# Moving the turns of the probabilities, the V product and the exponentials within a slot of an attention kernel

## The diff under test

On TensorE the slot's order becomes: scores of group i, V product of group i-3 (before: of group i-2, at the slot's end), gate, query block, turns of group i-2 and of the expert rows, output of group i-3. On ScalarE the four exponentials of group i-1 run together at the head of slot i, then the copy of oT, a copy for the query, the copy of pT, and another copy for the query. On VectorE the maxima come ahead of the reciprocal; the subtraction for oT_lo, the rows' normalization, the batch's sum and the split of the queries move accordingly. Lines with only "..." leave out bodies that move unchanged, save for the index of the group, and context.

```diff
--- before.py
+++ after.py
@@ -1132,22 +1132,6 @@
                 p = (SLOTS // TPB) * b + k // TPB
                 step, w, j = places(b, k)
                 r = k % 2
-                if step == 1 and live(w, TILES):
-                    gate(w, j)
-                if isinstance(i, int) and i == GROUPS + 1:
-                    dense(0)
-                    dense(1)
-                if live(i - 2, GROUPS):
...
-                    mm.then_inc(m["pT_done"], 1)
                 if live(i, GROUPS):
 
...
@@ -1162,8 +1146,24 @@
                     for h in range(HG):
                         mm = pe.matmul(B_S[r][:, h, :], qT[g % 2][:, h, P * t:P * t + P], batch_keys, start=True, stop=True)
                     mm.then_inc(m["s_done"], 1)
-                if step == 0 and live(w, TILES):
-                    row_turn(w, j)
+                if live(i - 3, GROUPS):
...
+                        mm = pe.matmul(B_O[KVC * odd:KVC * odd + KVC, 0:D], v_cur[:], pT[1 - r][:, odd::2, :],
+                                       start=True, stop=True)
+                    mm.then_inc(m["pv_done"], 1)
+                if step == 1 and live(w, TILES):
+                    gate(w, j)
+                if isinstance(i, int) and i == GROUPS + 1:
+                    dense(0)
                 if step == 2 and live(w, TILES) and gathered(w):
 
                     at_least(pe, "chosen", w + 1)
@@ -1185,8 +1185,20 @@
...
-                if k % SLOTS != 3:
-                    query(b, k)
+                query(b, k)
+                if live(i - 2, GROUPS):
...
+                    mm.then_inc(m["pT_done"], 1)
+                if step == 0 and live(w, TILES):
+                    row_turn(w, j)
                 if live(i - 3, GROUPS):
 
...
@@ -1211,31 +1223,17 @@
                             mm = mm3(pe, y, oT_hi[1 - r][:, q, :], oT_lo[1 - r][:, q, :], wo_hi[:, 2 * gp + q, :],
                                      wo_lo[:, 2 * gp + q, :], start=False, stop=last)
                     mm.then_inc(m["y_done"], 1)
+                if isinstance(i, int) and i == GROUPS + 1:
+                    dense(1)
                 if isinstance(i, int) and i == GROUPS + 2:
                     dense(2)
                     dense(3)
                     first_turns()
-                if k % SLOTS == 3:
-                    query(b, k)
                 if piece_of(i - 2, B - 1):
                     at_least(pe, "pT_sb", i - 1)
...
-                if live(i - 2, GROUPS):
...
-                    mm.then_inc(m["pv_done"], 1)
 
...
@@ -1306,11 +1304,21 @@
                 r = k % 2
                 if isinstance(i, int) and i == -4:
...
-                if k % TPB == 0 and live(p + 1, QUADS):
-                    nope((k // TPB + 1) % 2, p + 1, 1)
                 if live(i - 1, GROUPS):
+
+                    at_least(act, "score_max", 2 * i - 1)
+                    at_least(act, "pT_done", i - 2)
+                    at_least(act, "recip_done", i - 2)
+                    exps(i - 1, 1 - r, 0)
                     at_least(act, "score_max", 2 * i)
                     exps(i - 1, 1 - r, 1).then_inc(m["exp_done"], 1)
+                if live(i - 3, GROUPS):
+                    at_least(act, "pv_done", i - 2)
+                    at_least(act, "y_done", i - 4)
+                    cols = oT[1 - r][:] if plain(i - 3) else oT_hi[1 - r][:]
+                    act.copy(cols, B_O[:, 0:D].rearrange("p (q n) -> p q n", q=2)).then_inc(m["oT_done"], 1)
+                if k % TPB and live(p + 2, QUADS):
+                    nope((k // TPB) % 2, p + 2, 0)
                 if live(i - 2, GROUPS):
                     at_least(act, "pT_done", i - 1)
                     at_least(act, "pv_done", i - 3)
@@ -1319,14 +1327,8 @@
...
-                if live(i, GROUPS):
-
-                    at_least(act, "score_max", 2 * i + 1)
-                    at_least(act, "pT_done", i - 1)
-                    at_least(act, "recip_done", i - 1)
-                    exps(i, r, 0)
                 if k % TPB and live(p + 2, QUADS):
-                    nope((k // TPB) % 2, p + 2, 0)
+                    nope((k // TPB) % 2, p + 2, 1)
...
@@ -1339,11 +1341,6 @@
...
-                if live(i - 2, GROUPS):
-                    at_least(act, "pv_done", i - 1)
-                    at_least(act, "y_done", i - 3)
-                    cols = oT[r][:] if plain(i - 2) else oT_hi[r][:]
-                    act.copy(cols, B_O[:, 0:D].rearrange("p (q n) -> p q n", q=2)).then_inc(m["oT_done"], 1)
                 if piece_of(i - 12, FOLDS) and i < 2 * SLOTS:
...
                 at_least(dve, "y_done", SLOTS * (bb + 1))
                 x2 = x_all[:, bass.ds(TPB * bb, TPB), :]
                 dve.tensor_tensor(x2, B_Y.rearrange("p (a d) -> p a d", a=TPB), x2, ALU.add).then_inc(m["x2_done"], 1)
+
+            def batch_moments(bb):
+
                 at_least(dve, "x2_done", bb + 1)
                 carry_wait()
                 for a in range(TPB):
@@ -1639,26 +1639,11 @@
...
-                if kn == 3 and live(nb + 1, B):
...
-                    dve.tensor_tensor(qc_lo[:], q, qc_hi[:].bitcast(F32), ALU.subtract).then_inc(m["qc_split"], 1)
-                if step == 1 and live(w, TILES) and not (isinstance(i, int) and i >= GROUPS):
-                    choose(w, [0, 1])
-                if live(i - 3, GROUPS) and not plain(i - 3):
...
+                if kn == 3 and live(nb - 1, B):
+                    batch_sum(nb - 1)
                 if t == 0 and live(p + 2, QUADS):
 
                     into = (k // TPB) % 2
@@ -1672,19 +1657,6 @@
                     dve.tensor_tensor(rope_s[:], a[:, ::-1, :], ropeT[:, 1:3, :], ALU.mult).then_inc(m["rope_parts"], 1)
...
-                if live(i - 1, GROUPS):
...
-                if (k - 2) % SLOTS == 0 and live(bv, B):
...
-                if step == 0 and live(w, TILES):
-                    row_low(w, j)
                 if live(i, GROUPS):
...
@@ -1697,14 +1669,46 @@
                                                      ALU.add, ALU.min, nmax[r][:, h:h + 1])
                         if h % 2:
                             e.then_inc(m["score_max"], 1)
+                if live(i - 1, GROUPS):
+                    at_least(dve, "exp_done", i)
+                    at_least(dve, "prob_normed", i - 2)
+                    dve.reciprocal(prec[1 - r][:], psum_h[1 - r][:]).then_inc(m["recip_done"], 1)
+                if step == 1 and live(w, TILES) and not (isinstance(i, int) and i >= GROUPS):
+                    choose(w, [0, 1])
+                if step == 0 and live(w, TILES):
+                    bw = b + (k // GPT - 3) // 2
+                    normal_rows(bw, (k // GPT - 1) % 2, w, bw)
+                if live(i - 3, GROUPS) and not plain(i - 3):
+                    at_least(dve, "oT_done", i - 2)
+                    at_least(dve, "y_done", i - 4)
+                    dve.tensor_tensor(oT_lo[1 - r][:], B_O[:, 0:D].rearrange("p (q n) -> p q n", q=2),
+                                      oT_hi[1 - r][:].bitcast(F32), ALU.subtract).then_inc(m["oT_lo_done"], 1)
                 if step == 1 and live(w, TILES) and not (isinstance(i, int) and i >= GROUPS):
                     choose(w, [2, 3, 4])
-                if kn == 2 and live(nb - 1, B):
-                    batch_sum(nb - 1)
-                if (kn == 3 or isinstance(i, int) and i == GROUPS + 2) and live(nb - 1, B):
+                if step == 0 and live(w, TILES):
+                    row_low(w, j)
+                if (k - 2) % SLOTS == 0 and live(bv, B):
...
+                if kn == 3 and live(nb - 1, B):
+                    batch_moments(nb - 1)
                     batch_spread(nb - 1)
...
+                if (kn == 2 or isinstance(i, int) and i == -SLOTS + 3) and live(nb + 1, B):
...
                 if isinstance(i, int) and i == -5:
...
@@ -1736,8 +1740,6 @@
                     dve.tensor_tensor(place_i[j][:, 0:1], place_sum[:], place_hi[:], ALU.subtract)
...
-                if step == 3 and live(w + 1, TILES):
-                    normal_rows(nb - 1, (k // GPT) % 2, w + 1, b + (k // GPT - 2) // 2)
                 if isinstance(i, int) and i == GROUPS:
...
@@ -1745,6 +1747,9 @@
...
                 if isinstance(i, int) and i == GROUPS + 2:
+                    batch_sum(nb - 1)
+                    batch_moments(nb - 1)
+                    batch_spread(nb - 1)
                     prepare(0)
                     prepare(1)
                     normal_rows(B - 1, 0, NS + 1, len(range(0, NS, 2)))
```

More of the change, by code:

```diff
@@ L1164, in slot @@
                     mm.then_inc(m["s_done"], 1)
-                if step == 0 and live(w, TILES):
-                    row_turn(w, j)
+                if live(i - 3, GROUPS):
+                    if (k - 3) % SLOTS == 0:
+                        at_least(pe, "v_ready", b + (k - 3) // SLOTS + 1)
+                    at_least(pe, "pT_sb", i - 2)
+                    at_least(pe, "oT_done", i - 3)
+                    if not plain(i - 4):
```

(53 more changed lines are left out.)

## The computation

```python
scores = (einsum('bhqd,bkhd->bhqk', q_nope, k_nope) + einsum('bhqr,bkr->bhqk', q_rope, k_rope)) * scale
good = (k_ids <= qs) & (k_ids >= qs - LOOKBACK)
scores = where(good[:, None, :, :], scores, NEG)
attn = softmax(scores, axis=-1)
out = einsum('bhqk,bkhd->bqhd', attn, v).reshape(b, lq, H * HD)
x = x + out @ W_o
...
gate_logits = einsum('nsd,de->nse', layernorm(x), gate_w) + gate_b
_, top_idx = top_k(gate_logits, 2)
all_out = relu(einsum('nsd,edo->nseo', layernorm(x), expert_w) + expert_b)
x = x + take_along_axis(all_out, top_idx[..., None], axis=2).mean(axis=2)
```

## Where the time went without the edit

| what | us |
|---|---|
| time before, median of 3 | 398.65 (397.29 to 399.25) |
| the profiled execution's own time | 397.97 |
| its span in the trace | 396.0 |
| TensorE matmul busy | 333.5 (84%) |
| VectorE busy | 274.9 (69%) |
| ScalarE busy | 247.5 (63%) |
| GpSimd busy | 227.8 (58%) |

### One profiled run, no edit

The page is one execution under the profiler, slowest core; times in us unless marked ns, Lnnn a source line. Parts: engine busy times, 40 slices in busy tenths (PEclk is TensorE's granted clock), DMA queues, the critical chain, the costliest instruction groups (busy, mean ns, idle before and its releaser), DMA issues.

```text
span 396.0 us, 9935 instructions
## 1 busy us (share of the span) xinstructions
PE 333.5 (84%) x2451; PEld 277.1 (70%) x2451; DVE 274.9 (69%) x1299; ACT 247.5 (63%) x843; POOL 227.8 (58%) x287
## 2 busy tenths in 40 slices
PE   0868999999879898988989898898988988799870
PEld 0656778777667777776777777777766767799750
DVE  2164878577688767778876877887677668756266
ACT  1232866888876777677677767767778635456440
POOL 4067646466975757576576757657655414677700
PEclk9999899999999999999999999999999999999995
DMA  8962711126121212132121213212221025566178
GB/s 288 343 250 83 266 55 55 55 71 171 55 81 56 81 61 99 53 103 83 53 80 67 92 53 106 80 53 80 80 82 54 2 68 156 173 198 190 50 256 293
DMA packets 28788, 45.29 MB, mean 114 GB/s; under 512 B 4428, under 2 KB 20191, under 8 KB 28112
## 3 DMA queue, kind: packets, MB, share of 16 engines
q1 hardware_dynamic: 25104, 37.30, 28.8%
q0 software_dynamic: 2960, 6.94, 4.9%
q10 hardware_dynamic: 688, 0.64, 0.6%
HBM read 26.46 MB, written 19.30 MB: 116 GB/s over the span
## 4 chain that ended last, share of the span: by engine, by line
issue 26%; PE 24%; POOL 23%; DVE 14%; DMA 5%; ACT 4%; POOLq 2%; DVEq 1%; ACTq 0%
POOL prob L1401 9%; PE psum L1163 4%; POOL slots L1421 4%; PE psum L681 3%; PE psum L1149 3%; PE psum L683 3%; PE psum L682 3%; DMA wcat<-in_w_kvc 2%; DVE nsc L1696 2%; POOL rope_c L1396 2%; DMA halves<-jout,jidx 2%; ACT prob L1257 2%; DVE x_all L1577 2%; POOL m_after L1378 1%; POOL mask L1386 1%
## 5 line engine op out<-in xcount | busy, mean ns | idle before, releaser
L1257 ACT ACTIVATE prob<-nsc,nmax 128x128 f32<-128x128 f32 x256 | 100.7, 395 | 62.7 <-DVE nmax L1696 62.7
L1401 POOL TENSOR_TENSOR prob<-prob,prec 128x512 f32<-128x512 f32 x64 | 67.2, 1050 | 27.3 <-DVE prec L1678 27.1
L1396 POOL TENSOR_TENSOR rope_c<-rope_c,rope_s 128x512 f32<-128x512 f32 x32 | 42.0, 1313 | 58.4 <-DVE rope_s L1672 58.3
L1696 DVE CUSTOM_DVE_ANT_0 nsc<-psum,mask 128x128 f32<-128x128 f32 x256 | 58.7, 285 | 18.7 <-PE psum L1163 13.3
L1163 PE MATMUL psum<-kT_all,qT 128*128 (+1 forms) x512 | 67.7, 275 | 1.2 <-DMA qT<-turned 1.2
L1163 PEld LDWEIGHTS psum<-kT_all,qT 128*128 128x128 f32 x512 | 62.2, 192 | 1.4 <-DMA qT<-turned 1.4
L1149 PE MATMUL psum<-ident,prob 128*128 128x128 f32 x256 | 41.8, 286 | 22.3 <-POOL prob L1401 22.3
L1149 PEld LDWEIGHTS psum<-ident,prob 128*128 128x128 f32 x256 | 26.9, 140 | 44.2 <-POOL prob L1401 36.3
L1257 ACT ACTIVATION_READ_ACCUMULATOR prob<-nsc,nmax 128x1 f32 x256 | 48.2, 188 | 0.0
L681 PE MATMUL psum<-qc_hi,wq_hi 96*128 96x256 f32 x128 | 41.6, 325 | 2.2 <-ACT qT L1300 0.9
L1443 POOL DMA_INDIRECT halves<-jout,jidx x33 | 32.8, 994 | 17.0 <-issue 6.8
(11 more groups left out here) (204 smaller groups left out, 821.1 us busy)
## 6 DMA issues: line engine op xcount, KB each, us to landing
turned<-rope_c SPq DMA_DIRECT2D x32, 256.0 KB, 2.0
qT<-turned SPq DMA_DIRECT2D x64, 128.0 KB, 2.4
wanted<-slots SPq DMA_DIRECT2D x33, 129.0 KB, 2.4
wo_raw<-in_w_o SPq DMA_DIRECT2D x2, 1024.0 KB, 15.9
we_raw<-in_expert_w SPq DMA_DIRECT2D x1, 2048.0 KB, 7.8
half<-halves SPq DMA_DIRECT2D x4, 512.0 KB, 7.1
x_all<-in_x SPq DMA_DIRECT2D x2, 640.0 KB, 18.4
slots<-pad_row SPq DMA_DIRECT2D x8, 129.0 KB, 3.7
```

Source lines behind the costliest of these rows:

```text
L1257: e = act.activation(prob[r][:, h, :], nsc[r][:, h, :], ACT.Exp, bias=nmax[r][:, h:h + 1], scale=-1.0, accum_out=psum_h[r][:, h:h + 1])
L1396: pool.tensor_tensor(into[:], into[:], rope_s[:], ALU.add).then_inc(m["rope_joined"], 1)
L1401: pool.tensor_tensor(p[:], p[:], prec[1 - r][:, :].unsqueeze(2).to_broadcast([P, HG, P]), ALU.mult).then_inc(m["prob_normed"], 1)
L1696: e = dve.tensor_tensor_reduce(nsc[r][:, h, :], B_S[r][:, h, :], mask[t][:], -SCALE, BIG, ALU.add, ALU.min, nmax[r][:, h:h + 1])
```

## Timing with the edit

New time over old: 0.974, so faster.

The changed kernel takes 388.52 us (median of 4 runs, 388.13 to 388.72) against 398.95 us for the kernel before in the same session: a ratio of 0.974, with an interval of 0.970 to 0.978, so 10.4 us won. The forecast was 377 us. In the two profiled executions the spans are 396.0 and 386.8 us.

The account below looks back on a forecast made before the run. TensorE's idle time bounds the gain: 34.6 - 30.7 = 3.9 us a period. Less 0.9 us for output waits leaves 3.0, times 7 periods is 21 us; 398.65 - 21 is about 377 us, range 367 to 390.

Parts of the forecast that it names:

- The main cause of the gain: At each slot's head TensorE waits for GpSimd's late probabilities, about 3.5 us a period; turning them later gives over half a slot more.
- The first failed step: In each steady batch period, output products sometimes wait on a new path; 0.9 us taken off the 3.9 us of TensorE idle time.
- The term for oT_lo: Output product waiting for ScalarE's copies and four exponentials, then VectorE's subtraction: 2.95 us, nearer 4 with hand-overs; cost 0.9 us a period.
- The cause that it gave for the oT_lo wait: After the turns, ScalarE copies pT, runs four exponentials and copies oT_hi, then VectorE subtracts: 2.95 us before output may start.
- the way in which the kernel would become slower: VectorE's subtraction behind maxima, gating and rope: output waits over half a microsecond every slot, period 35 us, about 403 us; slower 0.13.
- the forecast's 31.5 (34.5 - 3.0): Each steady batch period was to lose 3.0 us, the 3.9 us of TensorE idle time less 0.9 for the new path.
- The second failed step: Of the attention loop's eight batch periods, seven gain 3.0 us each, 21 us in all.
- the first batch gives nothing: In the first full batch TensorE is busy 41.16 of 41.50 us, so no gain was counted there.
- the end costs little: The last slots, with a batch sum moved behind them, were to cost little; no size was given.

## Afterwards

### Why the prediction was right in its direction and wrong in its size

**The main cause of the gain was named rightly.** The kernel became 10.4 us faster because TensorE no longer waits for the probabilities; it did not become 21 us faster because new waits behind VectorE's queue took back 1.9 us a period, where 0.9 us were forecast, and six periods gained instead of seven. The forecast said that TensorE waits at the head of each slot for probabilities of GpSimd, and that turns later in the slot would end this. Before, this wait was 22.3 us in 38 places; in the changed kernel it is nil, and the time fell from 398.95 to 388.52 us. Moving nothing but these turns took the wait away too and shortened the steady batch period from 34.5 to 33.4 us, while the whole change brings it to 32.8. But with the turns alone the time fell by only 2.7 us, to 395.14 us: the end of the wait turns into time only together with other moves of the change. Splitting ScalarE's exponentials again left the period at 32.8 us, so the run of four is not one of those that count. What the earlier V product gives was not measured by itself.

**The first failed step is the price of the new waits.** The forecast took 0.9 us a period, all of it for an output product that waits on the path pT, four exponentials, oT_hi, oT_lo. The 3.9 us that TensorE stood idle in a period became a gain of 1.7, so 2.2 us were lost again. The trace shows where 1.9 us of them went: 1.2 us in the steady period in which TensorE waits to turn the row for the gate, and about 0.7 us in which weight loads of the output wait for oT_lo (3.6 us from 116 to 288 us, some 5.2 periods). The term for oT_lo was about right in size, and some of that wait had stood there before. The term for the row was missing: the change puts the normalization of each row into the slot of its turn, where it stood in the slot before, and the forecast did not follow that line of the diff.

**The cause that it gave for the oT_lo wait was wrong.** It is not ScalarE's path: with the exponentials split, slot by slot nothing changed. It is VectorE's queue. In slot 4 of the changed kernel VectorE works from 156.3 to 162.2 us with no more than a fifth of a microsecond of pause; this is its queue and the turn on TensorE (start us, us, engine, instruction):

```profile
159.12 0.68 DVE L1656 TENSOR_TENSOR rope_c<-psum,ropeT 128x512 f32<-128x512 f32 x1
159.72 0.68 DVE L1657 TENSOR_TENSOR rope_s<-psum,ropeT 128x512 f32<-128x512 f32 x1
...
159.93 0.37 ACT L1319 CAST oT_hi<-psum 128x256 fp32r<-128x256 f32 x1
...
160.32 0.28 DVE L1668 CUSTOM_DVE_ANT_0 nsc<-psum,mask 128x128 f32<-128x128 f32 x1
...
160.48 1.27 POOL L1393 TENSOR_TENSOR rope_c<-rope_c,rope_s 128x512 f32<-128x512 f32 x1 [1.33 <-DVE rope_s L1657]
...
161.16 0.17 DVE L1675 RECIPROCAL prec<-psum_h 128x4 f32<-128x4 f32 x1
161.25 0.65 DVE L1621 TENSOR_SCALAR row<-x_all,mv,rstd 128x256 f32 x1
...
161.82 0.41 DVE L1684 TENSOR_TENSOR oT_lo<-psum,oT_hi 128x256 fp32r<-128x256 f32 x1
161.95 0.44 PE L1098 MATMUL psum<-ident,row 128*128 128x128 f32 x2 [0.78 <-DVE row L1621]
```

The input oT_hi is there at 160.30 us, but oT_lo starts at 161.82, behind rope, maxima, reciprocal and row. With rope products of 32 columns instead of 256 this slot fell from 4.90 to 3.80 us; with the row ahead of the maxima and the products behind oT_lo it fell to 3.75. The forecast had named VectorE's queue, but only as the way in which the kernel would become slower, with over half a microsecond in every slot; the subtraction does stand behind rope, maxima and gate steps now, and its wait came to 0.7 us in a whole period. That all of the missing gain lies in this queue is not shown: with the short products the time was still 386.23 us and the period 32.27 us, since another slot rose, as told next.

**Part of the row's delay is a collision with GpSimd.** In the rows above the row takes 0.65 us, until 0.15 us after GpSimd's sum has ended; before the change all 16 rows took 0.40 to 0.42 us, and none started while GpSimd computed. With short rope products the row of slot 0 started 0.08 us behind GpSimd's division and took 1.11 us, and the slot rose from 4.42 to 5.01 us; where the row was put ahead of the maxima, it started 0.16 us ahead of GpSimd's sum and took 0.40 us. The Trainium skill, page "SBUF — State Buffer", section "Who interferes with whom", says that a tensor_scalar of VectorE can use the port pair that it shares with GpSimd, and that the one that issues first holds it for its whole instruction. The trace agrees: 0.40 us for a row that started first, 1.11 us for one that started second.

**Why no reordering gave the rest.** Taking the row ahead of the maxima removed all row waits (7.1 us) and won only 2.6 us by the medians (385.91 us), since the wait for oT_lo grew from 2.9 to 8.3 us. Moving the rope products and GpSimd's sum back emptied slot 4 and filled slots 3 and 0: 387.52 us. The row ahead of the maxima together with the products moved back in slots 0 and 4 alone shortened these two and lengthened slots 2 and 6: 390.30 us. The shortest time that each slot had in the changed kernel and the kernels made from it adds up to 31.2 us a period, so the forecast's 31.5 (34.5 - 3.0) lies within what the single slots reached, but no kernel reached it in all. That it can be had at once is not shown.

**The second failed step is the number of periods.** The forecast counted seven. Six full ones gave 9.8 us; the last batch, in which no further query is made, became only 0.05 us shorter (TensorE had waited 2.6 us for probabilities in it, and now waits 1.2 us for oT_lo, 0.4 us for a row and 0.5 us for nothing that the profile shows), and the start, the first batch and the end together 0.65 us longer. The forecast that the first batch gives nothing was right, as was that the end costs little. Six periods with 1.6 us for seven with 3.0 make up nearly the whole miss.

### What to carry to other kernels

When a producer is given more time by moving its consumer, list for every moved line what its own consumer is and how long before it now stands: here one row, normalized right ahead of its turn in a full queue, cost more (1.2 us a period) than the path that had been costed (0.9 us forecast, 0.7 us measured). A wait that is taken away from an in-order queue comes up at the next thing in the same queue, so cost the queue to its last wanted result, not one entry. An operation whose result is wanted in a later slot (here the rope products) can be moved behind those that are wanted in this one only together with its place in the queue that consumes it: 409.98 us with VectorE's products moved alone, 387.52 us with GpSimd's sum moved too. Even then the slots to which it moves must have room; here they had none, and the period stayed at 32.8 us.

### What the runs showed of the hardware

A small operation of VectorE on data in the local memory can take several times its own duration when it starts just behind one of GpSimd: the row of 128x256 took 0.40 to 0.42 us with nothing of GpSimd running at its start, and 1.11 us when it started 0.08 us behind GpSimd's division; a cast of 128x8 took 0.17 us alone and 1.40 us beside two operations of GpSimd in a row. In the steady batches of the kernel before, the same cast took 0.66 to 1.06 us beside the division, in the changed kernel 0.17 to 0.25 us. The busy time of VectorE counts that waiting as work. And a busy TensorE hides waits: with the same products its busy time rose by 1.05 us a period. At 170.2 us in the changed kernel a weight load had waited 0.22 us for oT_lo, and TensorE counts as busy throughout, as its product starts 0.02 us before the recorded end of the one before. Such waits come to some 0.7 us a period; where the rest of the 1.05 us comes from was not taken apart.
